# Keys kept by head: key products summed on TensorE, the solve fed with raw keys, inverse norms as a power on GpSimd

## The diff under test

- Keys and queries are projected by channel for all tokens at once (`k_sb`, `q_sb`, bank 4 and 5), and by token as well. A selector matrix `head_sel` lets TensorE sum squares and products over the 8 channels of a head, and put the sums straight into lanes.
- VectorE makes the key-key products, seven of them, without reductions; GpSimd the query-key products, eight of them.
- Keys stay raw. The inverse norms (`rnorm`, 128 x 64 for keys and 128 x 64 for queries) are made by GpSimd's `pow` with an exponent of -0.5. They go into the gates (`brk`), the masks (`bdm`, `dmq`) and `gmq`.
- The sign-and-floor work on the modulation rows moves behind the first attention's outputs; the modulation weights are loaded in two parts, the first 128 of 384 KB ahead.

```diff
@@ gpsimd
             root(s_var, NT, mv[:, :, 1], 0, rstd[:, :], s_rstd)
-            pool.wait_ge(s_gates, 1)
-            pool.wait_ge(s_w, 16 * NWA)
-            link(pool.tensor_tensor(w_out_sb[:, :], w_out_sb[:, :], rows[:, 0, :], ALU.mult))
...
+            def inverse_norms(i):
+                pool.wait_ge(s_ss, i + 1)
+                pool.tensor_tensor(rnorm[:, i, :], ss[:, i, :], minus_half[:, 0:1].broadcast_to([P, L]), ALU.pow).then_inc(s_norm, 1)
+
+            inverse_norms(0)
+            pool.wait_ge(s_ksb, 1)
+            pool.wait_ge(s_qsb, 1)
+            for k in range(C):
+                if k == DECAY_MASK_AT:
+
+                    pool.wait_ge(s_decay, 2)
+                    pool.tensor_tensor(bdm[:, :, :, :], dm[:, :, :, :], rows_of(brk).unsqueeze(3).broadcast_to([P, N, C, C]), ALU.mult).then_inc(s_mask_k, 1)
+                pool.tensor_tensor(qk_prod[:, :, k * C:C * C:C + 1], q_c[:, :, k:C], k_c[:, :, 0:C - k], ALU.mult).then_inc(s_amp, 1)
+
+            pool.wait_ge(s_kl, 1)
+            pool.tensor_tensor(kd[:, :, :, :], k_l[:, :, :].rearrange(n3, i=C),
                                dm[:, :, C - 1, :].unsqueeze(3).broadcast_to([P, N, C, DH]), ALU.mult).then_inc(s_kd, 1)
             diagonal = gdiag[:, :, :, :].rearrange("p n k r -> p n (k r)")[:, :, DH:DH * R:R + 1]
             pool.tensor_copy(diagonal, gm[:, :, C - 1:C].broadcast_to([P, N, DH])).then_inc(s_gdiag, 1)
+            inverse_norms(1)
+            pool.wait_ge(s_norm, 2)
+            rq = rnorm[:, 1, :].rearrange("p (n i) -> p n i", i=C)
+            link(pool.tensor_tensor(gmq[:, :, :], gm[:, :, :], rq, ALU.mult))
+            link(pool.tensor_tensor(dmq[:, :, :, :], dm[:, :, :, :], rq.unsqueeze(3).broadcast_to([P, N, C, C]), ALU.mult))
+            pool.wait_ge(s_qraw, 1)
+            pool.tensor_tensor(qg[:, :, :, :], q_raw[:, :, :].rearrange(n3, i=C),
+                               gmq[:, :, :].unsqueeze(3).broadcast_to([P, N, C, DH]), ALU.mult).then_inc(s_qg, 1)
             pool.wait_ge(s_amc, 1)
-            link(pool.tensor_tensor(am[:, :, :, :], am[:, :, :, :], dm[:, :, :, :], ALU.mult))
+            link(pool.tensor_tensor(am[:, :, :, :], am[:, :, :, :], dmq[:, :, :, :], ALU.mult))
@@ scalar
-            act.wait_ge(s_ss, 1)
-            act.activation(ss[:, :, :], ss[:, :, :], ACT.Sqrt).then_inc(s_norm, 1)
@@ vector
             for k in range(1, C):
                 link(dve.tensor_tensor(flat[:, :, k * C:C * C:C + 1], flat[:, :, (k - 1) * C:(C - 1) * C:C + 1], a[:, :, k:C], ALU.mult))
...
+            for k in range(1, C):
+                dve.tensor_tensor(kk_prod[:, :, k * C:C * C:C + 1], k_raw[:, :, 0:C - k], k_c[:, :, k:C], ALU.mult).then_inc(s_kk, 1)
+
+            def squared_norms(i):
+                dve.wait_ge(s_ssum, i + 1)
+                dve.tensor_scalar(ss[:, i, :], bank(7)[:, i * L:(i + 1) * L], L2_EPS * L2_EPS, None, ALU.max).then_inc(s_ss, 1)
+
+            squared_norms(0)
             dve.wait_ge(s_norm, 1)
-            link(dve.reciprocal(ss[:, :, :], ss[:, :, :]))
...
+            link(dve.tensor_tensor(brk[:, 1, :], gl[:, 1, :], rnorm[:, 0, :], ALU.mult))
+            link(dve.tensor_tensor(brk[:, 0, :], brk[:, 1, :], rnorm[:, 0, :], ALU.mult))
             dve.sem_inc(s_decay, 1)
...
-            for j in range(C - 1):
-                m = C - 1 - j
-                t4 = tmp[:, 0:DH * N * m].rearrange("p (d n i) -> p d n i", d=DH, n=N)
-                link(dve.tensor_tensor(t4, k4[:, :, :, j + 1:C], k4[:, :, :, j:j + 1].broadcast_to([P, DH, N, m]), ALU.mult))
-                link(dve.tensor_reduce(lm[:, :, j + 1:C, j], t4.rearrange("p d n i -> p n i d"), AX, ALU.add))
-            dve.wait_ge(s_rhs, 2)
-            link(dve.tensor_tensor(lm_psum, lm[:, :, :, :], bdm[:, :, :, :], ALU.mult))
+            squared_norms(1)
+            dve.wait_ge(s_mask_k, 1)
+            dve.wait_ge(s_kks, 1)
+            link(dve.tensor_tensor(lm_psum, bank(6).rearrange("p (n i j) -> p n i j", n=N, j=C), bdm[:, :, :, :], ALU.mult))
@@ tensor
-            for s in range(NSEG):
-                last = pe.matmul(psum[0:L, s, 0:3 * D + 2 * H], hT[:, s * L:(s + 1) * L], w_in_sb[:, :], start=True, stop=True)
...
+            def by_head(dst, lhsT_of, rhs_of):
+                for par in range(2):
+                    for j in range(NSEG // 2):
+                        last = pe.matmul(dst[32 * j:32 * j + 32, :], lhsT_of(par), rhs_of(2 * j + par), start=(par == 0), stop=(par == 1),
+                                         tile_position=(0, 32 * j), skip_group_check=True)
+                return last
...
+            pe.matmul(bank(4), w_in_sb[:, D:2 * D], hT[:, :], start=True, stop=True).then_inc(s_proj, 1)
...
+            pe.wait_ge(s_sq, 1)
+            by_head(bank(7)[:, 0:L], lambda par: head_sel[:, par, :], lambda s: sq_k[:, segment(s)]).then_inc(s_ssum, 1)
...
+            pe.wait_ge(s_kk, C - 1)
+            by_head(bank(6), lambda par: head_sel[:, par, :], lambda s: chunks_of(kk_prod, s)).then_inc(s_kks, 1)
...
+            pe.wait_ge(s_amp, C)
+            by_head(bank(4), lambda par: head_sel[:, par, :], lambda s: chunks_of(qk_prod, s)).then_inc(s_ams, 1)
```

More of the change, by code:

```diff
@@ L49, in adaln_block @@
     WARM_NORM = 4
-    RHS_AT = 2
+    DECAY_MASK_AT = 2
     NO = 4
@@ L140, in adaln_block @@
         s_proj = sem("projected")
-        s_qkv_act = sem("projection_out_act")
-        s_qkv_dve = sem("projection_out_dve")
-        s_lanes = sem("lanes_transposed")
-        s_sq = sem("squares")
-        s_qraw = sem("q_lanes_out")
[L146 to L152, removed]
+        GATES_DONE, KEYS_DONE, KV_DONE, QUERIES_DONE, QTOK_DONE = 1, 2, (4, 6), 7, 8
+        s_ksb = sem("column_keys_out")
+        s_qsb = sem("column_queries_out")
+        s_kv_out = sem("token_keys_and_values_out")
+        s_q_out = sem("token_queries_out")
+        s_zero_act = sem("key_products_zeroed_act")
+        s_sq = sem("squares")
+        s_ssum = sem("squares_summed")
+        s_kk = sem("key_products")
+        s_kks = sem("key_products_summed")
+        s_lanes = sem("lanes_transposed")
+        s_gates_out = sem("gates")
+        s_ss = sem("squared_norms_clamped")
+        s_norm = sem("inverse_norms")
+        s_decay = sem("decays_then_scaled_write_gates")
+        s_kl = sem("k_lanes_out")
+        s_qraw = sem("q_lanes_out")
         s_kd = sem("k_decayed")
@@ L209, in adaln_block @@
             early = gb("projections_then_products", [P, PPS])
-            qkv = early[0:L, 0:3 * NSEG * D].rearrange("p (s g d) -> p s g d", s=3, g=NSEG)
-            gates = early[0:L, 3 * NSEG * D:3 * NSEG * D + 2 * NSEG * H].rearrange("p (s g h) -> p s g h", s=2, g=NSEG)
+            fronts = [early[:, i * T:(i + 1) * T] for i in range(7)]
+            kv_tok = early[:, 0:2 * T].rearrange("p (s b c) -> p b s c", s=2, b=NSEG // 2)
+            k_tok, v_tok, q_tok = fronts[0:3]
+            k_sb, q_sb, sq_k, sq_q = fronts[3:7]
             pp, at = [], 0
@@ L245, in adaln_block @@
             tb1 = tb[:, 1].rearrange("p i n k r -> p (i n k r)")
+            NC_ALL = NSEG * N
+            kk_prod = tb1[:, 0:NC_ALL * C * C].rearrange("p (c e) -> p c e", e=C * C)
+            qk_prod = amp[:, :, :, :, :].rearrange("p d n i j -> p (d n i j)").rearrange("p (c e) -> p c e", e=C * C)
+            assert NC_ALL * C * C == TB and len(fronts) * T <= PPS
             SS, SD = (NSEG - 1) * DH * DH, (NSEG - 1) * D
@@ L593, in _ @@
             root(s_var, NT, mv[:, :, 1], 0, rstd[:, :], s_rstd)
-            pool.wait_ge(s_gates, 1)
-            pool.wait_ge(s_w, 16 * NWA)
-            link(pool.tensor_tensor(w_out_sb[:, :], w_out_sb[:, :], rows[:, 0, :], ALU.mult))
[L599 to L604, removed]
+            pool.wait_ge(s_win, 32)
+            for par in range(2):
+                pool.tensor_copy(w_gates[:, :, par, par * H:(par + 1) * H],
+                                 w_in_sb[:, 3 * D:3 * D + 2 * H].rearrange("p (c h) -> p c h", c=2)).then_inc(s_wg, 1)
+            link(pool.memset(qk_prod, 0.0))
             link(pool.memset(gdiag[:, :, :, :], 0.0))
@@ L609, in _, with rows_of @@
             pool.sem_inc(s_mask, 1)
+            def rows_of(t):
+                return t[:, 0, :].rearrange("p (n i) -> p n i", i=C)
+            k_c, q_c = (t.rearrange("p (c i) -> p c i", i=C) for t in (k_sb, q_sb))
             n3 = "p d (n i) -> p n i d"
[L612 to L629, removed]
+            def inverse_norms(i):
[11 more added lines that the diff above has]
+            pool.tensor_tensor(kd[:, :, :, :], k_l[:, :, :].rearrange(n3, i=C),
                                dm[:, :, C - 1, :].unsqueeze(3).broadcast_to([P, N, C, DH]), ALU.mult).then_inc(s_kd, 1)
@@ L671, in _ @@
                                    sh[:, n].unsqueeze(1).broadcast_to([P, C, R, DH]), ALU.mult).then_inc(s_op, 1)
+            pool.wait_ge(s_gates, 1)
+            pool.wait_ge(s_w, 32)
```

(138 more changed lines are left out.)

102 lines of the change are left out of this document (50 added, 52 removed).

## The computation

```python
q = _l2norm(qkv[:, :, 0])          # a / max(norm(a), 1e-12), over the 8 channels of a head
k = _l2norm(qkv[:, :, 1])
v = qkv[:, :, 2]
alpha = jax.nn.sigmoid(x @ Wg.T + bg)
beta = jax.nn.sigmoid(x @ Wb.T + bb)
def step(S, inp):
    q_t, k_t, v_t, a_t, b_t = inp
    Sk = jnp.einsum('bhij,bhj->bhi', S, k_t)
    a = a_t[..., None, None]
    b = b_t[..., None, None]
    S = a * (S - b * Sk[..., :, None] * k_t[..., None, :]) + b * v_t[..., :, None] * k_t[..., None, :]
    o = jnp.einsum('bhij,bhj->bhi', S, q_t)
    return (S, o)
```

## Baseline

| what | value |
|---|---|
| median of 3 runs | 258.92 us (257.68 to 259.84) |
| profiled execution, span of its slowest core (7) | 256.2 us |
| spans of its eight cores | 250.7 to 256.2 us |
| busy: TensorE, VectorE, ScalarE, GpSimd | 210.0, 178.8, 109.6, 151.1 us |
| granted TensorE clock, mean of core 7 | 0.903 |

### Profiler output for the unedited kernel

How to read it: one execution, slowest core, us unless ns; L and a number is a source line. 1 busy time by engine, 2 the same in 40 slices (tenths; PEclk the granted TensorE clock), 3 DMA queues, 4 the chain that set the end, 5 groups by cost and what they waited for, 6 DMA issues and landing times.

```text
span 256.2 us, 3664 instructions; the slowest of 8 cores (250.7 to 256.2 us)
## 1 busy us (share of the span) xinstructions
PE 210.0 (82%) x1219; PEld 133.9 (52%) x1219; DVE 178.8 (70%) x378; ACT 109.6 (43%) x215; POOL 151.1 (59%) x229
## 2 busy tenths in 40 slices
PE   6794479779999997687761999999998939969994
PEld 6534124234575456573311444545444839869992
DVE  3476999999999404515682688778897384895991
ACT  2246001001110002615540687888878645655761
POOL 2050799589994499403013476676668353355992
PEclk9797579979999999959995699999999985979998
DMA  6100000000000000030466012222201240005001
GB/s 130 58 0 0 5 0 0 0 0 0 0 0 3 0 0 0 0 117 9 135 139 97 0 64 61 64 61 65 61 12 54 71 97 0 0 1 143 24 3 41
DMA packets 10162, 9.71 MB, mean 38 GB/s; under 512 B 1312, under 2 KB 8544, under 8 KB 10144
## 3 DMA queue, kind: packets, MB, share of 16 engines
q1 hardware_dynamic: 9856, 9.09, 14.0%
q10 hardware_dynamic: 288, 0.39, 0.6%
HBM read 8.02 MB, written 1.46 MB: 37 GB/s over the span
## 4 chain that ended last, share of the span: by engine, by line
PE 43%; DVE 27%; DMA 9%; POOL 9%; ACT 5%; issue 4%; SPq 1%; DVEq 0%; POOLq 0%; ACTq 0%
PE psum L1427 9%; POOL act_lo L714 5%; PE psum L1531 4%; PE psum L1556 4%; PE psum L1570 3%; DVE negm L1164 3%; PE psum L1398 3%; DMA ks<-score_rows 3%; DMA wmod_sb<-wmod 3%; PE psum L1342 2%; PE psum L1390 2%; DVE psum L1050 2%; DVE wz L1052 2%; DVE tb L1060 2%; PE psum L1599 2%
## 5 line engine op out<-in xcount | busy, mean ns | idle before, releaser
L1164 DVE TENSOR_REDUCE negm<-psum 128x1 f32<-128x512 f32 x64 | 42.3, 689 | 15.1 <-PE psum L1531 13.8
L714 POOL TENSOR_TENSOR act_lo<-ks,act_hi 128x256 fp32r<-128x256 f32 x36 | 28.8, 821 | 17.4 <-ACT act_hi L909 17.3
L860 ACT ACTIVATE ex<-psum 128x1024 f32<-128x1024 f32 x32 | 32.4, 1021 | 12.4 <-PE psum L1556 12.2
L1531 PE MATMUL psum<-ks,qs 128*128 128x512 bf16 x64 | 25.1, 400 | 6.0 <-DMA ks<-score_rows 5.5
L1599 PE MATMUL psum<-h_hi,w_hi 128*128 128x256 f32 x72 | 22.2, 308 | 0.4 <-DVE ks L1266 0.4
L1427 PE MATMUL psum<-amp,ident 128*128 128x128 f32 (+1 forms) x64 | 22.6, 526 | 0.0
L1266 DVE TENSOR_TENSOR ks<-psum,ex 128x256 f32<-128x256 f32 x36 | 14.9, 417 | 9.8 <-ACT ex L898 9.6
L1570 PE MATMUL psum<-ex,v_ext 128*32 128x256 f32 x256 | 20.9, 399 | 0.8 <-ACT ex L860 0.7
L1601 PE MATMUL psum<-h_lo,w_hi 128*128 128x256 f32 x72 | 21.5, 298 | 0.0
L1600 PE MATMUL psum<-h_hi,w_lo 128*128 128x256 f32 x72 | 21.4, 297 | 0.0
L909 ACT ACTIVATE act_hi<-ks 128x256 fp32r<-128x256 f32 x36 | 15.0, 416 | 13.1 <-DVE ks L1273 11.8
(11 more groups left out here) (266 smaller groups left out, 492.6 us busy)
## 6 DMA issues: line engine op xcount, KB each, us to landing
w_raw<-w_experts SPq DMA_DIRECT2D x9, 384.0 KB, 3.1
cb_first<-combine_rows SPq DMA_DIRECT2D x8, 128.0 KB, 5.3
ex<-combine_rows SPq DMA_DIRECT2D x8, 128.0 KB, 3.4
score_rows<-parts SPq DMA_DIRECT2D x2, 288.0 KB, 3.5
qs<-score_rows SPq DMA_DIRECT2D x2, 288.0 KB, 4.7
ks<-score_rows SPq DMA_DIRECT2D x2, 288.0 KB, 7.1
wmod_sb<-wmod ACTq DMA_DIRECT2D x1, 384.0 KB, 6.5
score_rows<-parts SPq DMA_DIRECT2D x2, 192.0 KB, 2.8
```

The costliest lines, as they stand in the source:

```text
L714: pool.tensor_tensor(act_lo[:, u % NA, :], hid[:, u % NH, :], act_hi[:, u % NA, :], ALU.subtract).then_inc(s_alo, 1)
L860: act.activation(ex[:, n % NX], psum[:, 3 + 2 * (n % 2):5 + 2 * (n % 2), :], ACT.Exp, scale=SCALE).then_inc(s_ex, 1)
L1164: dve.tensor_reduce(negm[:, w % 2, i // 2, i % 2:i % 2 + 1], ring_bank(u), AX, ALU.max, negate=True).then_inc(s_rel_dve, 1)
L1531: pe.matmul(dst, qs[:, p, tt * P:(tt + 1) * P], ks[:, g, p, :], start=True, stop=True).then_inc(s_ring, 1)
```

## A guess before measuring

GpSimd's chain with two powers was to delay TensorE's second transfers, and TensorE to bound all behind, so the delay of 3 to 4 us stays: 259 + 4 = 263 us, between 252 and 269.

## On the chip

The edit cost 1.8% of the run time.

The changed kernel took 263.79 us, the median of 4 runs (262.69 to 264.69); the kernel before, on the same chip, 258.96 us. The ratio is 1.0183, with a 95% interval of 1.0129 to 1.0238: slower by 1.8%, or 4.8 us. The profiled execution took 263.58 us, with a span of 261.9 us on its slowest core (5). In some executions the cores of one die run longer at a lower granted clock, or the whole takes over 1.5% longer than the kernel's fastest; the ratios leave these out.

A forecast was written before the change was run, and what follows sets the result against it.

The forecast's parts named there:

- The price of a power: GpSimd's inverse norms: 0.155 us a column and 0.4 fixed, an estimated 10.3 us for 64 columns, twice.
- The rival that I had named: GpSimd's powers at half the slope, 5 us each: products near 46 us, kernel about 251; faster by over 1% had 0.22.
- Where it bites: Keys' power before write mask and solve; both powers before GpSimd's output-factor products, starting at 56 us instead of 51.9.
- The front: Start of the kernel: modulated input ready near 9.5 us instead of 12.8, keys' squared norms at 19 us.
- From the power to the solve: After the keys' power: query products and mask 3.4 us, matrix and right-hand side 2; solve from about 35 us.
- VectorE's gain: VectorE's path to the solve gains some 7 us: solve from about 35 us instead of 41.6, done near 45.
- GpSimd's own work and the products' start: GpSimd's chain: about 16 us of work around the two powers, output-factor products from 19 + 20.6 + 16 = 56 us.
- The sum: TensorE's second transfers near 68 us instead of 64.9, perhaps another 1 us for the clock; 3 to 4 us stays.
- The clock's microsecond: TensorE, partly idle before the second transfers, may need its clock to rise again: another 1 us.

## Looking back

### Why the prediction held, and where it did not

I had forecast 263 us, between 252 and 269; 263.8 us was measured, against 259.0 before. The cause forecast was the cause, but several of the sizes were off, and that the total came so near is in part luck.

**The main cause** is the power of minus one half on GpSimd over 128 x 64 values, twice, at 10.53 us each. With both powers replaced by ScalarE's square root and VectorE's reciprocal, all else of the change kept, the kernel took 254.7 us, 1.5% faster than before; with only the keys' power replaced, 253.9 us, and with only the queries' one replaced, 261.7 us. With the two powers alone put into the kernel before, it took 272.3 us, 4.8% slower. So the rest of the change is worth about 4 us, and the powers cost the changed kernel 9 us.

**The price of a power: right.** I had drawn it out from two narrow ones in the profile before, 0.71 us for 2 columns and 1.02 for 4, to 10.3 us for 64. The rival that I had named, a price per column that falls with the width, is out: the slope between 4 and 64 columns is 0.158 us, against 0.155 between 2 and 4.

**Where it bites: right.** I had the keys' power ahead of the solve, and both ahead of GpSimd's output-factor products. The chain of waits of the changed kernel passes through both. The point to watch is the start of TensorE's second transfer sums (the second transfers), from which on TensorE works almost without a gap. VectorE's path did gain: the solve started at 38.3 us instead of 41.6. It was no use, as GpSimd came to the products at 60.2 us instead of 51.9, and TensorE needs all of them before its second transfers.

**The front: wrong, the term that was mis-sized.** I had the modulated input ready near 9.5 us and the keys' squared norms at 19; they came at 13.5 and 21.7. The weights did arrive sooner: the ScalarE function that waits for them ran at 5.6 us instead of 7.8. But VectorE's four normalisations took 4.9 us instead of 1.1, because GpSimd zeroed the new query-key products (3.51 us) beside them. With the zeroing held back until they were done they took 1.1 us, and the keys' power started at 17.4 to 18.2 us on five of the eight cores, against 21.0 to 22.1 us: there the modulated input was ready at 9.6 to 10.7 us, close to what I had forecast. The other three cores gained less or nothing: on two of them TensorE's warm-up matmuls ahead of the transposes ended last, and on the third the weights came late. The page "SBUF — State Buffer" of the Trainium skill, section "SBUF: two separate sides", calls the SBUF ports that VectorE and GpSimd share an exclusive lock, held for a whole instruction by a GpSimd operation or by a VectorE operation in a two-port mode, which a `tensor_scalar` such as the normalisation can enter. The trace agrees: one normalisation lasted 3.80 us on the slowest core, against 0.34 unhindered; the difference is about the zeroing's length, and it ended 0.1 us after the zeroing.

**From the power to the solve: mis-sized.** I gave 5.4 us to the query products, the mask, the matrix and the right-hand side; from the end of the keys' power (32.2 us) to the solve it took 6.1 us. Two multiplications of 64 columns that fold the norms into the gates took 1.28 and 1.08 us beside GpSimd's products; in the kernel without powers the second of them took 0.22 us. With the start of the power 2.7 us late, VectorE's gain was 3.3 us, not 7.

**GpSimd's own work and the products' start: mis-sized.** I had 16 us around the powers. From the first power's start to the products it took 60.24 - 21.69 = 38.55 us, of which the powers are 21.05, so the work around them was 17.5. Two of its multiplications took 1.87 and 1.72 us beside VectorE's work on the transfers; in the kernel without powers they took 1.36 and 1.27. With the later start (2.7 us), this work (1.5) and the powers (0.45) the products began at 60.2 us, not at 19 + 20.6 + 16 = 55.6.

**The sum: near by offset.** At the second transfers I had a delay of about 3 us and a further 1 us for a clock that must rise again; the traces of the slowest cores show 5.6 us of delay, and the means over eight cores 4.9. The products began 4.6 us later than my terms add up to. But they took 9.4 us where I had 10.5, and TensorE went on 0.8 us after their end where I had 1.5. The clock's microsecond did not arise: the granted clock was 1.00, or 2.4 GHz, from 57 to 70 us. It had been 0.67 during TensorE's warm-up from 48 to 57 us, but that ended well before the products did. In the measured times the delay is 4.8 us, and the forecast 4. Runs of one kernel spread over 2 us, so the times do not tell 4 from 4.8 apart.

**What did not come back.** Taking both powers out takes 21 us of work from GpSimd and 9 us from the kernel. The change had also moved seven warm-up matmuls of TensorE behind the end of the solve, where they take 8.9 us; before, they ran during the solve and took 6.3. While GpSimd was the limit this cost nothing, as the products ended after the first transfers. With the powers gone and the warm-up ahead of the wait for the solve again, the kernel took 249.0 us, the median of 4 runs (245.9 to 250.1), 5.7 less than without the powers alone.

### What to carry to other kernels

Price an operation of GpSimd by its own rows in the profile, at two widths, and draw the line: a power that looks cheap at 4 columns (1 us) is 10 us at 64. Then ask on whose chain it stands. A later engine that needs two chains gives back only the shorter of the two savings, so find the next limit, here a warm-up behind a wait, before a number is promised. When work moves to GpSimd, look at what VectorE does at that moment: here a fill of zeros of 3.5 us held up a normalisation of 0.34 us for its whole length.

### What the runs showed of the hardware that was not expected

**VectorE held up by GpSimd.** In the changed kernel the delay of the normalisation is there in all eight cores (one instruction of 3.67 to 3.81 us instead of 0.34). A rarer one sits in VectorE's two additions of transfer products, 128 x 512, which stand beside GpSimd's output-factor products. In every core of the kernel before the first took 1.0 us and the second 1.8. In the kernel without powers and with the early warm-up the first took 6.3 us in two of the eight cores. The view of that line in core 0 and in core 1 (durations ns min/median/max, first and last start us); in core 0 the long one is the first, from 44.8 to 51.1 us:

```profile
L1092 DVE TENSOR_TENSOR tb<-tb x2: 680/3495/6310, 44.8 to 51.0; 128x512 f32<-128x512 f32 x2
```

```profile
L1092 DVE TENSOR_TENSOR tb<-tb x2: 1045/1430/1814, 45.5 to 46.5; 128x512 f32<-128x512 f32 x2
```

Core 0 started its second transfers at 59.46 us, core 1 at 53.78 us, and their spans were 248.3 and 243.0 us. GpSimd's eight products took 9.43 us in core 0 and 10.34 in core 1, so the engine that VectorE waited beside ran faster. As the time is that of the slowest core, such a stall can decide a run: in the profiled execution of the kernel before with the two powers, the slowest core (275.2 us) had one of 6.9 us. It need not: in the kernel without powers, with the warm-up still behind the solve, core 0 had one of 6.3 us and started its second transfers at 58.3 us, among the other cores' 58.1 to 60.9. Why it strikes some cores and not others wasn't tried.

**The warm-up and the clock.** The same 14 warm-up passes took 6.28 us during the solve of the kernel before and 8.93 us behind it in the changed one. The stretches of both (us, busy us of PE, PEld, DVE, ACT and POOL with counts, granted clock, DMA share, GB/s), of the kernel before and then of the changed one:

```profile
41.00:48.00 7.00, 6.74 (x16) 2.77 (x15) 6.76 (x8) 1.20 (x2) 6.88 (x17) 1.00 0.00 0
```

```profile
41.00:48.00 7.00, 2.74 (x16) 0.35 (x8) 6.66 (x11) 1.20 (x2) 7.00 (x3) 0.74 0.00 0
48.00:57.00 9.00, 8.39 (x14) 3.66 (x15) 8.82 (x15) 0.00 (x0) 8.71 (x6) 0.67 0.00 1
57.00:70.00 13.00, 11.82 (x33) 5.13 (x31) 8.89 (x11) 0.69 (x2) 12.94 (x22) 1.00 0.00 0
```

Ahead of the warm-up TensorE of the changed kernel had been busy for 2.7 of 7 us, and the granted clock over the warm-up was 0.67, a mean of the two levels 1.2 and 2.4 GHz. In the kernel before it ran on from the query-key sums and the clock was 1.00.
